# Two key tiles at a time in the order of the 64-dimension attention

**Trace summary.** One profiled execution on the slowest core, in us unless ns is written; L12 is line 12 of the kernel. 1 busy time (PEld: TensorE's weight loads), 2 busy tenths in 40 slices (PEclk: granted clock), 3 DMA queues, 4 the chain that ended last, 5 costly groups with the idle time before them and its releaser, 6 DMA issues. The chain is left out here.

```text
span 962.2 us, 16134 instructions; the slowest of 8 cores (959.9 to 962.2 us)
## 1 busy us (share of the span) xinstructions
PE 840.9 (87%) x5660; PEld 355.5 (37%) x5660; DVE 655.2 (68%) x1348; ACT 557.2 (58%) x1030; POOL 409.0 (43%) x353
## 2 busy tenths in 40 slices
PE   3688867899999999999998479868999999999796
PEld 2344323344444445444445234312223322222342
DVE  3667866788878887888766677677766666751234
ACT  2245662677777886887662037603665665556594
POOL 4523502566666665666656434220311243100263
PEclk9899987999999999999999779957999999999798
DMA  5100001000000000000000100000100012000000
GB/s 164 46 3 7 25 21 47 1 1 1 1 2 1 1 1 1 1 1 1 2 1 13 34 13 12 2 11 5 27 26 26 2 48 64 1 1 1 1 1 11
DMA packets 17518, 15.14 MB, mean 16 GB/s; under 512 B 4596, under 2 KB 13558, under 8 KB 17438
## 3 DMA queue, kind: packets, MB, share of 16 engines
q1 hardware_dynamic: 14800, 11.65, 4.4%
q10 hardware_dynamic: 2638, 2.46, 0.9%
HBM read 12.27 MB, written 0.26 MB: 13 GB/s over the span
## 5 line engine op out<-in xcount | busy, mean ns | idle before, releaser
L1026 ACT ACTIVATE exps<-banks 128x512 f32<-128x512 f32 (+1 forms) x272 | 160.8, 597 | 158.2 <-PE banks L936 156.0
L1547 POOL TENSOR_TENSOR wide_acc<-wide_acc,exps 128x512 f32<-128x512 f32 (+1 forms) x164 | 208.3, 1270 | 89.8 <-ACT exps L1481 78.3
L1115 DVE TENSOR_REDUCE cross_mpart<-banks 128x1 f32<-128x400 f32 (+1 forms) x256 | 138.2, 571 | 73.0 <-PE banks L913 71.0
L1579 DVE TENSOR_REDUCE wide_mpart<-banks 128x1 f32<-128x400 f32 (+1 forms) x256 | 139.0, 572 | 56.6 <-PE banks L1359 44.3
L1481 ACT ACTIVATE exps<-banks 128x512 f32<-128x512 f32 (+1 forms) x208 | 123.3, 597 | 78.4 <-PE banks L1381 66.8
L1393 PE MATMUL banks<-exps,values 128*64 128x256 f32 (+1 forms) x832 | 136.2, 406 | 0.0
L950 PE MATMUL banks<-exps,values 128*32 128x256 f32 (+1 forms) x832 | 129.8, 392 | 0.2 <-ACT cross_oT L1034 0.2
L1380 PE MATMUL banks<-wide_Q,keys 128*128 128x256 f16 (+1 forms) x416 | 103.9, 276 | 2.6 <-issue 1.8
L1381 PE MATMUL banks<-wide_Q,wide_whole 128*128 128x256 f16 (+1 forms) x416 | 103.5, 276 | 0.0
L1359 PE MATMUL banks<-keys,wide_Q 128*128 128x400 f16 (+1 forms) x256 | 83.7, 356 | 20.2 <-DVE wide_mpart L1579 13.7
L479 POOL TENSOR_TENSOR keys<-cross_raw,cross_hi 128x512 f16<-128x512 f32 (+1 forms) x32 | 30.2, 947 | 150.0 <-ACT cross_hi L472 149.6
(11 more groups left out here) (231 smaller groups left out, 1205.3 us busy)
## 6 DMA issues: line engine op xcount, KB each, us to landing
moe_whole<-in_moe_w SPq DMA_DIRECT2D x16, 256.0 KB, 3.0
wide_whole<-in_ctx ACTq DMA_DIRECT2D x1, 768.0 KB
wide_whole<-in_ctx SPq DMA_DIRECT2D x1, 768.0 KB
wide_whole<-in_wide_wk ACTq DMA_DIRECT2D x1, 512.0 KB, 3.9
wide_whole<-in_wide_wv ACTq DMA_DIRECT2D x1, 512.0 KB, 7.0
queries_apart<-room SPq DMA_DIRECT2D x32, 16.0 KB, 1.8
room<-in_wide_wq SPq DMA_DIRECT2D x1, 512.0 KB, 3.5
wide_wo<-in_wide_wo SPq DMA_DIRECT2D x1, 512.0 KB, 3.9
```

The costliest lines, as they stand in the source:

```text
L1026: nc.scalar.activation(P[0:kn[kt], (g * STEPS + s) % 8].rearrange("p j q -> p (j q)"), psB[0:kn[kt], s % 2], ACT.Exp, scale=SCALE).then_in ...
L1115: nc.vector.tensor_reduce(mpart[:, t, j, part:part + 1], k.ps[:, score_banks[ch % AB], 0:cuts[part + 1] - cuts[part]], AX.X, ALU.max).then ...
L1547: nc.gpsimd.tensor_tensor(out[0:kn[t]], out[0:kn[t]], exps_of(p, t)[0:kn[t]], ALU.add).then_inc(p_summed, 1)
L1579: nc.vector.tensor_reduce(mpart[:, t, 1 - i, part:part + 1], k.ps[:, SCORE_BANKS[ch % AB], 0:cuts[part + 1] - cuts[part]], AX.X, ALU.max). ...
```

**Starting point.**

| what | value |
|---|---|
| timed runs | 965.0 us median (964.02 to 965.38) |
| profiled execution, span of the slowest core | 962.2 us (all cores 959.9 to 962.2) |
| granted TensorE clock, mean of each core | 0.942 to 0.948 |
| TensorE busy | 840.9 us, 87% |
| VectorE busy | 655.2 us, 68% |
| ScalarE busy | 557.2 us, 58% |
| GpSimd busy | 409.0 us, 43% |

**Task.**

```python
q = (x @ Wq).reshape(B, N, 16, 64).transpose(0, 2, 1, 3)        # N = 256
k = (context @ Wk).reshape(B, M, 16, 64).transpose(0, 2, 1, 3)  # M = 1601
v = (context @ Wv).reshape(B, M, 16, 64).transpose(0, 2, 1, 3)
sim = jnp.einsum('bhid,bhjd->bhij', q, k) * 64 ** -0.5
attn = jax.nn.softmax(sim, axis=-1)
out = jnp.einsum('bhij,bhjd->bhid', attn, v)
out = out.transpose(0, 2, 1, 3).reshape(B, N, 1024) @ Wo + bo
...
x = _layernorm(x + _L0_attn_ref(x, ...), axis=-1)
x = _layernorm(x + _L0_xattn_ref(x, ctx, ...), axis=-1)          # this one
x = _layernorm(x + _L0_ffn_ref(x, ...), axis=-1)
x = _layernorm(x + _L1_attn_ref(x, ...), axis=-1)
x = _layernorm(x + _L1_xattn_ref(x, ctx, ctx, ...), axis=-1)
x = _layernorm(x + _L1_ffn_ref(x, ...), axis=-1)
```

**Modification.** TensorE takes the tiles in groups of two (0 and 1, 2 and 3, ..., and 12 alone): the transposed scores of both, then the weighing of the two tiles of the group before, then the units of both. At the head of a pair only tile 12 of the pair before is left to weigh. ScalarE issues two exponentials and then the units of both tiles. The orders of VectorE and GpSimd are left as they are.

```diff
-    LAG = 2
...
+    def tiles_at(t):
+        return range(t, min(t + 2, KT))
...
                 # TensorE
-                        for t in range(KT):
-                            scoresT(b, b * 8 + p, p, t)
-                            if t >= LAG:
-                                weigh(b, b * 8 + p, p, t - LAG)
+                        for first in range(0, KT, 2):
+                            for t in tiles_at(first):
+                                scoresT(b, b * 8 + p, p, t)
+                            if first:
+                                for t in tiles_at(first - 2):
+                                    weigh(b, b * 8 + p, p, t)
                             elif b or p:
-                                weigh(b if p else b - 1, b * 8 + p - 1, (p - 1) % 8, KT - LAG + t)
-                            for u in share(us, t):
-                                unit(b, p, u)
+                                weigh(b if p else b - 1, b * 8 + p - 1, (p - 1) % 8, KT - 1)
+                            for t in tiles_at(first):
+                                for u in share(us, t):
+                                    unit(b, p, u)
 
                 over_batches(body)
-                for t in range(KT - LAG, KT):
-                    weigh(NB - 1, NB * 8 - 1, 7, t)
+                weigh(NB - 1, NB * 8 - 1, 7, KT - 1)
...
                 # ScalarE
-                        for t in range(KT):
-                            exps(b * 8 + p, p, t)
-                            if t == LAG - 1 and (b or p):
+                        for first in range(0, KT, 2):
+                            for t in tiles_at(first):
+                                exps(b * 8 + p, p, t)
+                            if first == 0 and (b or p):
                                 copy_out(b, b * 8 + p, p)
-                            for u in share(us, t):
-                                if u[0] == "C2":
-                                    copy_high(b * 8 + p + 1, (p + 1) % 8, u[2])
-                                else:
-                                    unit(b, u)
+                            for t in tiles_at(first):
+                                for u in share(us, t):
+                                    if u[0] == "C2":
+                                        copy_high(b * 8 + p + 1, (p + 1) % 8, u[2])
+                                    else:
+                                        unit(b, u)
```

**Forecast.** TensorE was taken to set the pace in the 64-dimension stage, though not throughout. 96 merged pairs save 23 us, 10 to 14 us is lost to VectorE waits, and 10 us net was expected: 955 us, range 943 to 967.

**After the run.** The edit cost 0.72% of the run time.

The changed kernel takes 973.2 us, the kernel before 965.2 us (medians of four runs each). In some runs of either kernel, one of the changed kernel's four among them (987.2 us), the cores of one die show a lower clock and the time is some per cent longer, so the ratios, the core medians and the later kernels' times are without such runs. The ratio is 1.0072, 95% interval 1.0055 to 1.0089: about 7 us slower.

The account below looks back on a forecast made before the run.

Parts of the forecast that it names:

- TensorE sets the pace, and a merged pair saves 0.24 us, 23 us in 96 pairs: 64-dimension stage: fewer passages between scores and weighing and double weighings save about 0.24 us a pair, 23 us over 96.
- The double run of units costs 0.10 to 0.15 us a pair, 10 to 14 us: Units of two tiles in one run: third score chunk waits for the first's reduction, losing 10 to 14 us.
- ScalarE's two exponentials in a row cost nothing: ScalarE in the stage: a whole burst of slack before the exponentials' banks are wanted, so nothing is charged.
- The strongest way to the other side: 96 bursts each stall 0.35 us on a VectorE reduction: 34 us lost against 23, 976 us; slower given 0.18.

Follow-up runs that it names:

- short maxima: VectorE's maxima in this stage read only the first 100 scores of each chunk: the kernel before takes 958.3 us with this edit, the change 937.9 us.

**Why the prediction was wrong.**

The prediction was 955 us (943 to 967), faster; the kernel takes 973.2 us, against 965.2 us before. The main cause: merging the weighing of two tiles does save TensorE its time, but the other work of two tiles then comes in one run (the double run), which wants its two score banks faster than VectorE frees them, and the waits eat the whole saving. In the stage (core 0, first transposed scores to last weighing) TensorE's waits for VectorE's maxima grew from 11.9 to 31.3 us, and the stage stayed at 367.7 us (367.5 before). With most of each chunk's scores left out of the maxima, so that one reduction takes 0.26 instead of 0.57 us, the same change shortened the stage by 17.6 us and the kernel by 20.4 us (958.3 to 937.9 us). Of the 18 us between prediction and time about 10 lie here. The other 8 us, which are also what the kernel lost against before, lie behind the stage: 3.4 us on the way out of it, and the rest on the slowest core.

Step by step.

*TensorE sets the pace, and a merged pair saves 0.24 us, 23 us in 96 pairs.* Right as far as the saving goes. In the changed kernel the weighing of two tiles takes 1.01 us between starts, where two single ones take 1.16, and in each pair there is one start of a weighing fewer, which comes 0.21 us after the scores matmul before it where two scores matmuls are 0.11 us apart. From the first scores to the last weighing TensorE was busy for 333.2 us where it was 351.2 before, 18.0 us less. With short maxima the stage became 17.6 us shorter in spite of 5.7 us of added waits, which makes 23.3 us. TensorE did not stay the limit throughout: 34.5 us of the stage were idle, against 16.3. The Trainium skill, "TensorEngine Tiling (Array Packing)", section "Key Properties", says that changing the tiling mode, and not just the tile, drains TensorE. The 0.21 us between 128-column f16 and 64-column f32 matmuls is in keeping with that, though no run here parts the mode from the type.

*The double run of units costs 0.10 to 0.15 us a pair, 10 to 14 us.* This is the step that failed: the term was mis-sized. The waits took all of the saving, some 18 to 23 us, or about 0.2 us a pair. The mechanism was named rightly (a third score chunk in the run waits for the first one's reduction), but its size was given without a row behind it, and VectorE's other work was left out. VectorE was busy for 286 of 360 us of the stage before (79%) and works in order, so the third chunk waits behind the keys' subtractions of the units before it too. One such wait in the trace is 1.30 us long, and 1.39 us of subtractions stand just ahead of the reduction. The listed waits grew by 19.4 us; they are counted from the modelled end of the matmul before, and by the distances between starts the stalled chunks of the stage came 24.6 us later in all than before (41.7 us against 17.1). With the double run and ScalarE's new order kept and the merging undone the stage took 381.6 us, 14.1 us more than before; with the merging kept and the first tile's units put between scores and weighing it took 358.3 us, 9.4 us less than the change. The two effects do not simply add: a saving of 23 us and a cost of 14.1 would have left 9 us of gain, and none was left.

A warning stood in the trace of the kernel before: 54.5 us in 101 weight loads were waits for VectorE already, hidden for the most part behind the weighing, so the reductions came late even before. They were not simply laid bare. From 160 to 515 us on core 0 the weight loads' waits grew from 45.1 to 65.7 us and the matmuls' from 11.9 to 31.3; the difference, the hidden part, stayed at 33 to 34 us. The same page of the Trainium skill, section "PSUM Bottleneck", says of tiling that it speeds up TensorE but not the emptying of PSUM, which may then become the bottleneck. Here TensorE was sped up by merging instead, and its waits for the engine that empties the two banks grew in the same way, though VectorE was no busier (284 us of the same 360) and itself waited 51.0 us for chunks, 44.3 before. That speaks for the uneven spacing rather than for VectorE's total work.

*ScalarE's two exponentials in a row cost nothing.* Not contradicted. With the merging and the units between scores and weighing, putting ScalarE back to one exponential at a time made the stage 4.8 us longer, so there the new order helps. With the change's own order on TensorE it was not tried.

*The end of the stage* was not in the sum. TensorE's wait for GpSimd's last sum grew from 0.53 to 2.04 us, the granted clock fell to 0.50 during it (from 524 to 530 us it was 0.50 instead of 0.76), and the output projection took 6.38 instead of 5.47 us. From the last weighing to the end of this projection's issue it is 14.0 us on core 0 where it was 10.6 us. It goes with that wait in all eight kernels on core 0: where the wait was 0.4 to 1.2 us this way out took 10.6 to 11.2 us, and where it was 1.9 to 2.2 us it took 12.0 to 14.0, in faster kernels too. The median core lost about this much: it went from 961.5 to 965.0 us. Why GpSimd's last sum came later was not tested.

*The slowest core* was not in it either. It went from 963.7 to 971.0 us, twice as much as the median core. In the profiled run core 5 spent 435.2 us behind the projection where core 0 spent 430.9, at a granted clock of 0.73 from 560 to 590 us against 0.88 on core 0 (0.93 on core 5 before). The Trainium skill, "TensorE: Matmul & The Clock Gate", section "What's actually happening", says that the slow clock is the default and activity releases it; the trace agrees, in that at the stage's end the clock went from 1.00 to 0.50 during the 2.04 us wait, and with the wait of 0.53 us it did not. Merging is not what makes single cores fare worse: in the order of before with short maxima one core took 435.4 us behind the projection, while no core of the merged kernel with short maxima took over 431.2. What does stays open.

*The strongest way to the other side* was 96 waits of 0.35 us, 34 us lost against 23, and 976 us. The time came out near it (973.2 us), but by another sum, so that is luck: about 23 us lost in the stage and 8 behind it. That the merging, with half of the units between scores and weighing, still leaves 23.7 us of waits, and so which other wait feeds them, stays open.

**What to carry to other kernels.**

Grouping an engine's own work to save passages between kinds of instruction also groups what it asks of the others; look at how many buffers the grouped requests have and how busy the engine that frees them is. Here, with two buffers, the same merging was worth nothing in the stage when VectorE was 79% busy and the units came in one run (367.7 us against 367.5), 9.2 us with half of them between scores and weighing (358.3), and 17.6 us when VectorE's reductions were cut to less than half; where between these it turns was not measured. Shorten the suspected engine's work in a copy of both kernels to learn how much of a saving it holds back. And look at the way out of a stage: a saving inside it does not help the work that another engine still has to finish at its end.

**What the runs showed of the hardware.**

Four f32 matmuls of 64 columns hold the next work back by 0.58 us and eight by 1.01 us, so 0.15 us of each group does not depend on how many matmuls it has. On core 0 the granted clock went from 1.00 to 0.50 during a TensorE wait of 2.04 us at the stage's end and was 0.50 from 524 to 530 us; with a wait of 0.53 us in its place it stayed at 1.00 until 524 us and was 0.76 from there to 530. Cores with equal work can differ by some us in one execution, and the metric is the slowest: 963.1 to 971.7 us in the changed kernel and 948.0 to 956.0 us in the order of before with short maxima, where the kernel before gave 959.9 to 962.2 and the change with short maxima 932.0 to 935.7.
